# Attention queries of four heads turned together, with their halves moved inside SBUF by DMA

**Profile.** The page is one execution under the profiler, slowest core; times in us unless marked ns, Lnnn a source line. Parts: engine busy times, 40 slices in busy tenths (PEclk is TensorE's granted clock), DMA queues, the critical chain, the costliest instruction groups (busy, mean ns, idle before and its releaser), DMA issues.

```text
span 437.7 us, 9547 instructions
## 1 busy us (share of the span) xinstructions
PE 398.2 (91%) x3546; PEld 298.9 (68%) x3546; DVE 352.8 (81%) x816; ACT 237.3 (54%) x515; POOL 191.3 (44%) x156
## 2 busy tenths in 40 slices
PE   2987998999999999999999999999999999999713
PEld 2865875767777777777677777767776777777501
DVE  4577786878797898977888996898997788885677
ACT  1345444567785675766575767476767233343150
POOL 2256134046774599755275616266528011111202
PEclk9998999999999999999999999999999999999955
DMA  8960000000000000000000000000000200000002
GB/s 263 262 223 1 1 0 2 1 2 0 2 2 1 1 0 3 1 1 1 1 2 1 1 2 2 1 1 2 1 1 1 97 2 1 1 0 2 1 0 96
DMA packets 6463, 10.85 MB, mean 25 GB/s; under 512 B 657, under 2 KB 4338, under 8 KB 6418
## 3 DMA queue, kind: packets, MB, share of 16 engines
q1 hardware_dynamic: 5986, 9.66, 7.3%
q10 hardware_dynamic: 432, 0.59, 0.4%
HBM read 9.20 MB, written 1.05 MB: 23 GB/s over the span
## 4 chain that ended last, share of the span: by engine, by line
PE 75%; DVE 12%; issue 6%; ACT 4%; DMA 1%; POOL 1%; ACTq 0%; DVEq 0%; POOLq 0%
PE ps L959 10%; PE ps L836 10%; PE ps L931 9%; PE ps L934 8%; PE ps L932 8%; PE ps L933 8%; PE ps L847 4%; PE ps L969 4%; PE ps L815 2%; PE ps L936 2%; PE ps L817 2%; PE ps L816 2%; DVE rec L1258 2%; DVE row_part L1189 2%; DMA wmod<-in_wmod_dram 1%
## 5 line engine op out<-in xcount | busy, mean ns | idle before, releaser
L679 ACT ACTIVATE probs<-ps 128x512 f32<-128x512 f32 x180 | 106.7, 595 | 150.1 <-PE ps L934 111.2
L480 POOL TENSOR_TENSOR swapped<-swapped,tab_sin 64x512 f32<-64x512 f32 x32 | 41.7, 1304 | 112.0 <-ACT swapped L633 111.8
L1186 DVE CUSTOM_DVE_ANT_0 ps<-ps,mask 128x128 f32<-128x128 f32 (+3 forms) x160 | 77.8, 495 | 13.7 <-PE ps L836 12.5
L836 PE MATMUL ps<-k_hi,q_hi 128*128 128x512 f32 (+2 forms) x240 | 81.9, 391 | 3.4 <-ACT swapped L633 1.6
L931 PE MATMUL ps<-q_hi,k_hi 128*128 128x512 f32 x180 | 77.6, 431 | 0.0
L934 PE MATMUL ps<-shift,ones_r 128*128 128x512 f32 x180 | 71.3, 396 | 0.0
L933 PE MATMUL ps<-q_hi,k_lo 128*128 128x512 f32 x180 | 71.1, 395 | 0.0
L932 PE MATMUL ps<-q_lo,k_hi 128*128 128x512 f32 x180 | 71.1, 395 | 0.0
L1250 DVE TENSOR_TENSOR added<-added,probs 128x512 f32<-128x512 f32 x70 | 68.9, 985 | 1.1 <-DVE added L1250 0.5
L483 POOL TENSOR_TENSOR q_full<-q_full,swapped 64x512 f32<-64x512 f32 x40 | 57.0, 1426 | 28.2 <-DVE swapped L1156 20.3
L1258 DVE RECIPROCAL rec<-ps 128x128 f32<-128x128 f32 x40 | 38.2, 956 | 27.6 <-PE ps L969 27.1
(11 more groups left out here) (164 smaller groups left out, 537.9 us busy)
## 6 DMA issues: line engine op xcount, KB each, us to landing
wqT<-in_wqT_dram SPq DMA_DIRECT2D x5, 288.0 KB, 11.9
x<-in_x_dram SPq DMA_DIRECT2D x2, 512.0 KB, 5.5
x<-in_x_dram SPq DMA_DIRECT2D x1, 1024.0 KB, 5.2
out_dram<-oT SPq DMA_DIRECT2D x4, 256.0 KB, 2.3
wkT<-in_wkT_dram SPq DMA_DIRECT2D x5, 192.0 KB, 12.2
wo<-in_wo_dram SPq DMA_DIRECT2D x1, 640.0 KB, 16.3
wmod<-in_wmod_dram ACTq DMA_DIRECT2D x1, 512.0 KB, 6.5
wgate<-in_wgate_dram SPq DMA_DIRECT2D x1, 512.0 KB, 14.4
```

The costliest lines, as they stand in the source:

```text
L679: nc.scalar.activation(probs[:, u % NP_, :], score_bank(u), ACT.Exp, scale=SCALE).then_inc(exp_done, 1)
L836: return nc.tensor.matmul(b[:, 0:wide], q_hi[g % 2][:, j, qt * P:(qt + 1) * P], k_hi[:, k0:k0 + wide], start=True, stop=True)
L1186: last = V.tensor_tensor_reduce(b[:, 0:w], b[:, 0:w], mask[:, CH - w:], 1.0, LOWEST, ALU.add, ALU.max, accum_out=dst)
```

**Starting point.**

| | before |
|---|---|
| median of 3 runs | 438.08 us (437.8 to 440.62) |
| profiled execution: time, span | 439.51 us, 437.7 us |
| TensorE matmul busy | 398.2 us (91%) |
| VectorE busy | 352.8 us (81%) |
| ScalarE busy | 237.3 us (54%) |
| GpSimd busy | 191.3 us (44%) |
| chain that ended last | PE 75%, DVE 12%, issue 6%, ACT 4% |
| HBM read, written | 9.20 MB, 1.05 MB |

**Task.**

```python
h = _layernorm(x) * (1 + ca) + sa
q_c = _rmsnorm(h @ w_q_a, g_q_a)                       # 96 latent columns
q = (q_c @ w_q_b).reshape(B, S, N_HEADS, QK_DIM).transpose(0, 2, 1, 3)
q_nope, q_rope = (q[..., :NOPE], q[..., NOPE:])
q_rope = q_rope * cos + _rotate_half(q_rope) * sin     # _rotate_half: [-second half, first half]
...
scores = jnp.einsum('bhqd,bhkd->bhqk', q, k) * scale   # then causal mask, softmax, @ v, @ w_o
x = x + ga * attention(h)
h = _layernorm(x) * (1 + cb) + sb
x = x + gb * (fp8_quant_dequant(h) @ fp8_quant_dequant(weight).T + bias)
```

**Modification.** Group 0 keeps its way, one head at a time. For groups 1 to 4 the weights are laid out so that a chunk's four projections are no longer four heads but four stacks: "n0" and "n1" hold the 64 unturned columns of two heads each, "rl" and "rh" the first and second 32 turned columns of all four heads. A stack still takes three matmuls and fills 128 partitions.

- VectorE copies "n0" or "n1" to a rounded high part and subtracts for the low part; "rl" and "rh" it multiplies by cosine and sine, from tables that are now 128 partitions wide.
- GpSimd makes the two sums of products over 128 partitions; four steps later ScalarE rounds both, and a step after that GpSimd subtracts both.
- SyncE moves the finished parts by DMA within SBUF to the places of each head: eight transfers of 64 partitions and sixteen of 32 partitions for each chunk. Row maxima and scores wait for these transfers.
- The steps of the pieces change, and so do the order and size of the table loads.

```diff
-    q_first, q_then = (10, 13, 16, 18, 22, 25, 28, 30), (3, 5, 7, 9, 16, 19, 28, 30)
+    stacked_first = (("rl", 0, 10), ("rh", 0, 13), ("n0", 0, 16), ("n1", 0, 19),
+                     ("rl", 1, 22), ("rh", 1, 25), ("n0", 1, 28), ("n1", 1, 31))
+    stacked_then = (("rl", 0, 3), ("rh", 0, 5), ("n0", 0, 8), ("n1", 0, 12),
+                    ("rl", 1, 18), ("rh", 1, 20), ("n0", 1, 22), ("n1", 1, 28))
...
+            def move_pair(g, c, kind):
+                which = ("n0", "n1").index(kind)
+                part = slice(c * CH, (c + 1) * CH)
+                sp.wait_ge(n_hi_done, 2 * chunk(g, c) + which + 1)
+                for half in range(2):
+                    sp.dma_start(q_hi[g % 2][0:KVL, 2 * which + half, part].bitcast(F32),
+                                 n_hi[half * KVL:(half + 1) * KVL, :].bitcast(F32)).then_inc(n_hi_out, 16)
+                sp.wait_ge(side_free, dve_pieces(SEQ[kind, g, c]))
+                for half in range(2):
+                    sp.dma_start(q_lo[g % 2][0:KVL, 2 * which + half, part].bitcast(F32),
+                                 n_lo[half * KVL:(half + 1) * KVL, :].bitcast(F32)).then_inc(n_lo_out, 16)
+            def move_turned(g, c, q, tiles, ready, out):
+                part = slice(c * CH, (c + 1) * CH)
+                sp.wait_ge(ready, 2 * chunk(g, c) + 2)
+                for n, tile in enumerate(tiles):
+                    for j in range(HG):
+                        sp.dma_start(q[g % 2][KVL + n * HALF:KVL + (n + 1) * HALF, j, part].bitcast(F32),
+                                     turned[j * HALF:(j + 1) * HALF, tile, :]).then_inc(out, 16)
+            for k in range(N_CHUNKS):
+                g, c = k // NCH + 1, k % NCH
+                move_pair(g, c, "n0")
+                move_turned(g, c, q_hi, (1, 3), r_hi_done, r_hi_out)
+                move_pair(g, c, "n1")
+                move_turned(g, c, q_lo, (0, 2), r_lo_done, r_lo_out)
...
-            def add(g, i):
...
-                if n > NPJ:
-                    pool.wait_ge(swap_done, turned(g, i))
-                    nc.gpsimd.tensor_tensor(half, half, tab_sin[KVL:DK, c * CH:(c + 1) * CH], ALU.mult).then_inc(sin_done, 1)
...
+            def combine(g, c):
...
+                for n, (to, of, how) in enumerate(((0, 1, ALU.subtract), (2, 3, ALU.add))):
+                    pool.wait_ge(*front[0])
+                    nc.gpsimd.tensor_tensor(turned[:, to, :], turned[:, to, :], turned[:, of, :], how).then_inc(pair_done, 1)
...
+            def remainder(g, c):
...
+                for n, (to, of) in enumerate(((0, 1), (2, 3))):
...
+                    nc.gpsimd.tensor_tensor(turned[:, to, :].bitcast(F32R), turned[:, to, :], turned[:, of, :],
+                                            ALU.subtract).then_inc(r_lo_done, 1)
...
-            def swap(g, i):
-                seq = SEQ["q", g, i]
-                act.wait_ge(side_free, dve_pieces(seq))
-                act.wait_ge(q_sum, g * NPJ + i + 1)
-                lo, mid = KVL, KVL + HALF
-                nc.scalar.activation(swapped[lo:mid, i % NSW, :], side_bank(seq)[mid:DK, :], ACT.Copy)
-                nc.scalar.activation(swapped[mid:DK, i % NSW, :], side_bank(seq)[lo:mid, :], ACT.Copy).then_inc(swap_done, 1)
...
+            def round_turned(g, c):
+                for n, (to, of) in enumerate(((1, 0), (3, 2))):
+                    act.wait_ge(pair_done, 2 * chunk(g, c) + n + 1)
+                    nc.scalar.activation(turned[:, to, :].bitcast(F32R), turned[:, of, :], ACT.Copy).then_inc(r_hi_done, 1)
...
+            def wait_queries(g, c, pairs, halves, first, count):
+                if g == 0:
+                    pe.wait_ge(first, count)
+                else:
+                    pe.wait_ge(pairs, 64 * (chunk(g, c) + 1))
+                    pe.wait_ge(halves, 128 * (chunk(g, c) + 1))
...
                 pe.wait_ge(side_free, dve_pieces(seq - NM))
-                if kind == "q" and g > 0:
-                    pe.wait_ge(swap_done, turned(g, i))
...
+            def pair(b, kind, g, c):
+                n = 2 * chunk(g, c) + ("n0", "n1").index(kind)
+                if n == 0:
+                    dve.wait_ge(q_sum, NSW + NPJ)
                 else:
+                    dve.wait_ge(n_hi_out, 32 * n)
+                    dve.wait_ge(n_lo_out, 32 * n)
+                V.tensor_copy(n_hi, b[:, :]).then_inc(n_hi_done, 1)
+                dve.wait_ge(n_hi_done, n + 1)
+                V.tensor_tensor(n_lo, b[:, :], n_hi.bitcast(F32), ALU.subtract).then_inc(side_free, 1)
+            def turn(b, kind, g, c):
...
+                        dve.wait_ge(r_hi_out, 128 * k)
+                        dve.wait_ge(r_lo_out, 128 * k)
+                part = slice(c * CH, (c + 1) * CH)
+                with_cos, with_sin = (0, 3) if kind == "rl" else (2, 1)
+                V.tensor_tensor(turned[:, with_cos, :], b[:, :], tab_cos[:, part], ALU.mult)
+                V.tensor_tensor(turned[:, with_sin, :], b[:, :], tab_sin[:, part], ALU.mult).then_inc(side_free, 1)
```

More of the change, by code:

```diff
@@ L71 @@
 NS, NM, NO, NP_, NTR, NSW = 2, 4, 2, 6, 4, 2
-HI_DELAY = 4
+STACKED = ("n0", "n1", "rl", "rh")
+HI_DELAY, LO_DELAY = 4, 5
 SHIFT_DELAY = 2
@@ L115, in plan @@
         if g < NG - 1:
-            for i, at in enumerate(q_then if g else q_first):
-                put(g * NU + at, "q", g + 1, i)
+            for kind, c, at in stacked_then if g else stacked_first:
+                put(g * NU + at, kind, g + 1, c)
             for i in range(N_EARLY):
@@ L151, in act_piece, with chunk @@
     return act_pieces(SEQ[kind, 0, i])
-def turned(g, i):
-    return (g - 1) * NPJ + i + 1
+def chunk(g, c):
+    return (g - 1) * NCH + c
+N_CHUNKS = (NG - 1) * NCH
 GATE_STEPS = [NU + u for u in (4, 6, 11, 13, 15, 17, 20, 22, 23, 26, 27)]
@@ L167, in to_round, with sums_at @@
 def to_round(s):
[L169 to L175, removed]
+    return [i for kind, g, i in STEPS.get(s - 2, ()) if kind == "q" and HG <= i < NPJ - 1]
+def sums_at(s, delay):
+    return [(g, c) for kind, g, c in STEPS.get(s - delay, ()) if kind == "rh"]
 PE_JOBS = (("mod1", 7), ("x00", 0), ("x01", 1), ("x10", 2), ("x11", 3), ("lat0", 4), ("lat1", 5), ("abs0", 3), ("lat2", 6),
@@ L186, in build @@
 def build(nc, x_d, wa_d, wqT_d, wkT_d, wrope_d, wrot_d, wv_d, wo_d, fwT_d, fb_d, cols_d, wmod1_d, wmod2_d, wgate_d,
-          ident_d, trig_d, tabc_d, tabs_d, mask_d, mask_kq_d, out_d):
+          ident_d, trig_d, tabc_d, tabs_d, tabf_d, mask_d, mask_kq_d, out_d):
     ctx = ExitStack()
@@ L211, in build @@
         tab_sin = sb("tab_sin", [P, S])
+        tab_second = sb("tab_second", [P, CH])
         modc = sb("modc", [P, 8])
@@ L249, in build @@
         rot = sb("rot", [P, 4, 4, HALF], F32, setup)
-        fill1 = sb("fill1", [P, 3488], F32, setup)
+        tab_first = sb("tab_first", [P, 2, CH], F32, setup)
+        fill1 = sb("fill1", [P, 2464], F32, setup)
         wrot = sb("wrot", [QL, (HG + 1) * ROPE], F32, setup)
@@ L280, in build @@
         swapped = sb("swapped", [P, NSW, CH], F32, odd)
+        turned = q_full
+        n_hi, n_lo = swapped[:, 0, :].bitcast(F32R), swapped[:, 1, :].bitcast(F32R)
         odd.close()
@@ L333, in build @@
         side_taken = sem("side_taken")
-        swap_done = sem("swap_done")
+        in_first = sem("in_first")
+        n_hi_done = sem("n_hi_done")
+        pair_done = sem("pair_done")
+        r_hi_done = sem("r_hi_done")
+        r_lo_done = sem("r_lo_done")
+        n_hi_out, n_lo_out = sem("n_hi_out"), sem("n_lo_out")
+        r_hi_out, r_lo_out = sem("r_hi_out"), sem("r_lo_out")
         sin_done = sem("sin_done")
@@ L367, in build, with stacks @@
         block = ctx.enter_context(nc.Block())
+        def stacks(w, g):
+            rows = w[:, g % 2, :]
+            mine = w_abs[:, g * HG:(g + 1) * HG, :]
+            return ((rows[:, 0:HG * KVL].rearrange("p (h n) -> p h n", h=HG), mine[:, :, 0:KVL]),
+                    (rows[:, HG * KVL:].rearrange("p (r h n) -> p r h n", r=2, h=HG),
+                     mine[:, :, KVL:DK].rearrange("p h (r n) -> p r h n", r=2)))
         def wait_read(eng, job):
@@ L396, in _ @@
             pair(1)
+            sp.dma_start(tab_second[KVL:DK, :], tabf_d[:, 2, :]).then_inc(in_sin, 16)
+            sp.dma_start(tab_sin[:, :], tabs_d).then_inc(in_sin, 16)
             sp.dma_start(wv[:, :], wv_d).then_inc(in_wv, 16)
@@ L402, in _ @@
             sp.dma_start(wmod2[:, :, :], wmod2_d).then_inc(in_wmod2, 16)
+            sp.dma_start(tab_cos[:, :], tabc_d).then_inc(in_cos, 16)
             sp.dma_start(wo[:, :, :], wo_d).then_inc(in_wo, 16)
             sp.dma_start(fwT[:, :, :], fwT_d).then_inc(in_fw, 16)
+            def move_pair(g, c, kind):
[22 more added lines that the diff above has]
+                move_turned(g, c, q_lo, (0, 2), r_lo_done, r_lo_out)
             sp.wait_ge(exp_done, NS + (NG - 1) * NU + 1)
-            sp.wait_ge(q_lo_done, NTR + NG * NPJ)
```

(161 more changed lines are left out.)

19 lines of the change are left out of this document (5 added, 14 removed).

**Effect.** Run time went up by 1.9%.

| | before | after |
|---|---|---|
| median of the runs taken together | 439.35 us (437.8 to 440.86, 4 runs) | 449.45 us (446.52 to 451.67, 4 runs) |
| ratio | | 1.0188, 95% interval 1.0125 to 1.025 |
| profiled execution: time, span | 439.51 us, 437.7 us | 451.67 us, 449.9 us |
| VectorE, ScalarE, GpSimd busy | 352.8, 237.3, 191.3 us | 362.5, 190.3, 102.5 us |
| fastest run | 437.8 us | 446.52 us, at a mean granted clock of 0.969 |

The kernel became slower by about 10 us.

What follows compares the result with a forecast made beforehand. The prediction took TensorE to set the pace where the change acts, with VectorE a close second. It summed 438.1 - 3.0 (half-copy waits) + 1.5 (new side-bank waits) = 436.6 us, range 430.5 to 444 us.

Steps and rivals of the forecast that it cites:

- The transfers, asked for several steps before their readers: Moves of finished parts: mostly hidden, no size given; tightest the first half of group 1, three steps after its last piece.
- The debit of 21.9 us more on VectorE: Two VectorE passes of 686 ns per piece instead of one: 2.74 us more each half, about 5.5 us each group.
- waits of TensorE for side banks: Part of VectorE's added work not filling its idle time: 1 to 2 us returns as TensorE waits, 1.5 in the sum.
- The credit of 3.0 us: TensorE's waits of 1.6 and 1.4 us for side banks, freed only after ScalarE's half copies, were to go.
- The strongest way to the other side: VectorE slower where above 90% busy: 7 us reaches TensorE, 442.1 us; late transfers, about 445; chance of over 1% slower 0.24.

**Why the prediction was wrong.**

The forecast was 436.6 us, no change, with a range up to 444 us; the changed kernel took 449.45 us in its first four runs and 451.5 us in four later ones, against 439.35 and 440.06 us before.

The main cause is one wait for buffers. The turned parts of a chunk lie in four tiles until transfers inside SBUF have read them, and the next chunk writes the same tiles. In group 0 the next chunk came before the transfers were through: VectorE stood for 5.8 us and TensorE for 3.1 us in the first trace, 6.0 and 3.3 us in the second, with 3.4 us at half clock behind it there. With other tiles for that one chunk alone, and nothing else altered, the kernel took 444.05 us in place of 451.5 us; by the fastest runs 440.27 us in place of 446.52 us. At the place of the wait itself the traces show 3.9 us of this, and 5.0 us with the stretch at half clock. Of the 12.2 us by which the first trace ends behind that of the kernel before, 4.4 us lie before the wait, 3.3 us at it, and 4.4 us in groups 1 to 3, where the kernel with the other tiles lost 2.3 us.

Point by point:

- The transfers, asked for several steps before their readers, were to be mostly hidden, the tightest being the first half of group 1. This step failed. The prediction asked who reads the moved parts, and that reader, the row maxima, hardly waited. It did not ask who writes the source tiles next, though that wait stands in the diff. Nor did it count the issuing: SyncE took 0.70 us for each of eight small transfers (5.58 us), and they stood behind 7.6 us of other transfers in the same queue (107.24 to 114.84 us), while one transfer landed 2.0 us after its issue. With four larger transfers for eight, of the same bytes, VectorE's wait fell to 3.2 us and the kernel took 447.03 us. The Trainium skill's page "DMA: Bandwidth & Descriptors", section "Issuing engines are not separate DMA queues", calls the issuing sequencer's time usually small relative to the DMA itself. Here the trace differs: 0.70 us of 2.0 us for one, and with eight in a row the issuing is the longer part.
- The debit of 21.9 us more on VectorE. Its passes measured as forecast, 681 to 692 ns on average, but its busy time rose by 9.7 us only (352.8 to 362.5 us). The 70 running additions of probabilities became shorter, 825 in place of 985 ns, which gives back 70 x 0.160 = 11.2 us of VectorE's time, while GpSimd was busy 102.5 us in place of 191.3 us. This credit was missing.
- Of that, 1 to 2 us was to come back as waits of TensorE for side banks. This term was too small, and its place was another. With the wait for tiles gone, TensorE still waited 7.0 us for VectorE between 47 and 410 us in ways that the list of the kernel before does not have: 4.3 us for added row sums, 1.8 and 0.9 us for side banks behind row maxima. In groups 1 to 3 three stacks stood between steps 18 and 22, VectorE was late for the added row sums of step 27, and TensorE waited 1.8, 1.3 and 1.2 us. With the stacks of two of these groups moved to the old steps as well, such waits fell to 4.0 us, the kernel took 438.93 us, and its fastest run 438.29 us against 440.27 us. So these steps cost 1 us by the traces and 2 us by the fastest runs. The difference of the two medians, 5.1 us, is larger since more runs of the mended kernel had the full clock (0.976 in six of ten).
- The credit of 3.0 us for the waits behind ScalarE's half copies. The waits went as forecast, but no time was won by it: with the wait for tiles and two of the three large waits for added sums mended, the fastest run stands at 438.29 us and that of the kernel before at 437.76 us, and the ratio is 0.998 (0.9925 to 1.0033). The traces show what took the place of the 3.0 us: the 4.0 us of new waits for VectorE. All listed waits of TensorE between 47 and 410 us sum to 6.4 us in the kernel before and to 7.0 us in this one. Even with both mended, the doubled passes cost about what the half copies gave back.
- The granted clock was in no term. In the first trace 4.5 us of the 12.2 us lie before unit 6 of group 0, with two more stretches at half clock than the trace before has; each lasts 3.4 us, and half of that, 1.7 us, is lost while TensorE is busy throughout. The kernel before has a run of 443.93 us at 0.966 too, and a kernel with the same table loads ran without such stretches, so this part is not shown to come from the change. Another stretch, near 200 us, stands behind a wait of 1.8 us for added sums, which a second execution had without one. Why the four later runs of the changed kernel all lay at 451.2 us or more stays open.
- The strongest way to the other side was put at VectorE above 90% busy, 442 us, and "more if the transfers come late: about 445 us". The second half came close to the mechanism, with late transfers, but not to the wait of the next writer; it gave them 3 us, and that wait cost 3.9 to 5.0 us by the traces and 6.25 us by the fastest runs.

**What to carry to other kernels.**

When work is replaced by transfers, follow both ends of each: who waits for the bytes, and who next writes the tiles that they are read from. Price a queue by the issues in front of the last transfer (here 0.6 to 0.7 us each, whatever their size) and not by the landing time of one. Before stacking pieces more tightly, look at what the same engine owes at the end of the stage, and at every "wait for all" behind it: with two stacks of each group moved later, a wait of 5.7 us came up there and the kernel took 453.71 us.

**What the runs showed of the hardware.**

The cost of issuing hardly depended on size: 1.23 us for two transfers of 128 KB (0.62 us each), 5.58 us for eight of 64 KB (0.70 us each), one right behind the other on SyncE.

An addition on VectorE with both inputs in SBUF was stretched while GpSimd worked on SBUF tiles. In the changed kernel the running sum took 0.68 us alone, and 1.67 us beside the two subtractions of GpSimd:

```profile
104.81 0.68 DVE L1371 TENSOR_TENSOR added<-added,probs 128x512 f32<-128x512 f32 x1
...
107.01 1.67 DVE L1371 TENSOR_TENSOR added<-added,probs 128x512 f32<-128x512 f32 x1
```

```profile
106.83 2.99 POOL L563 TENSOR_TENSOR q_full<-q_full 128x512 fp32r<-128x512 f32 x2 [5.71 <-ACT q_full L715]
```

The Trainium skill's page "SBUF — State Buffer", section "Who interferes with whom", says that a VectorE instruction with two SBUF inputs contends with a GpSimd instruction that reads SBUF. By that rule the two contend here, and the trace agrees: 1.67 us against 0.68 us. The transfers are not what stretched it: from 114.60 to 115.30 us, with the DMA engines 0.89 busy and GpSimd idle, such an addition took 0.68 us again:

```profile
114.61 0.68 DVE L1371 TENSOR_TENSOR added<-probs 128x512 f32<-128x512 f32 x1
```

A short stall of TensorE can cost more than itself: in one execution of the changed kernel the granted clock was 0.50 for 3.4 us after TensorE had been busy 1.70 of 5.00 us, and the group ended 1.1 us later than in another, where TensorE had been busy 1.90 of 5.00 us and the clock stayed at 1.00.
